# Taylor linear attention: the state with features on partitions, the output with tokens on partitions

**Profile.** The page is one execution under the profiler, slowest core; times in us unless marked ns, Lnnn a source line. Parts: engine busy times, 40 slices in busy tenths (PEclk is TensorE's granted clock), DMA queues, the critical chain, the costliest instruction groups (busy, mean ns, idle before and its releaser), DMA issues.

```text
span 735.8 us, 16151 instructions
## 1 busy us (share of the span) xinstructions
PE 566.6 (77%) x4430; PEld 458.6 (62%) x4431; DVE 426.2 (58%) x1285; ACT 261.0 (35%) x657; POOL 373.4 (51%) x455
## 2 busy tenths in 40 slices
PE   0056769999997779997999998899996672588870
PEld 0055256666766568896889887677784441477760
DVE  5756696777774336664566665366776631266650
ACT  0011235655563124443444444354442130222210
POOL 5623487777770430018771200577651677077773
PEclk9985579999999989999999999799998775699985
DMA  7998915544540484459765543212200632554410
GB/s 225 337 284 269 282 47 141 125 120 124 154 99 1 70 307 131 134 138 299 224 179 143 150 128 115 86 53 80 71 18 1 242 136 106 138 149 130 133 33 0
DMA packets 126765, 103.07 MB, mean 140 GB/s; under 512 B 10213, under 2 KB 115842, under 8 KB 125936
## 3 DMA queue, kind: packets, MB, share of 16 engines
q10 hardware_dynamic: 58480, 37.39, 18.1%
q1 hardware_dynamic: 54608, 35.00, 16.8%
q0 software_dynamic: 13648, 30.32, 13.2%
HBM read 49.82 MB, written 48.58 MB: 134 GB/s over the span
## 4 chain that ended last, share of the span: by engine, by line
PE 47%; DVE 15%; issue 11%; DMA 10%; POOL 8%; ACT 4%; ACTq 1%; DVEq 1%; SPq 0%; POOLq 0%
PE psum L1333 8%; PE psum L1366 7%; POOL out L522 5%; DVE arena L310 4%; DMA rows<-slots 4%; PE psum L1222 4%; POOL slots_f L515 3%; PE psum L1315 3%; DMA stage<-token_rows 3%; PE psum L1415 3%; PE psum L1348 3%; PE psum L1231 2%; PE psum L1332 2%; PE psum L1205 2%; DVE path L601 2%
## 5 line engine op out<-in xcount | busy, mean ns | idle before, releaser
L455 POOL DMA_INDIRECT slots<-token_rows,dest x96 | 106.0, 1105 | 36.9 <-issue 29.0
L1333 PE MATMUL psum<-arena,leaf_place 128*128 x504 | 116.6, 316 | 0.4
L1366 PE MATMUL psum<-arena,leaf_place 128*128 x504 | 116.8, 316 | 0.0
L459 POOL DMA_INDIRECT sort_then_gather<-sorted_out,dest x64 | 60.5, 945 | 84.4 <-DMA sorted_out<-leaf_place 54.5
L1315 PE MATMUL psum<-eye,rows 128*128 128x128 f32 x252 | 70.3, 285 | 31.4 <-DMA rows<-slots_f 19.9
L1366 PEld LDWEIGHTS psum<-arena,leaf_place 128*128 128x128 f32 x504 | 80.0, 200 | 4.7
L1333 PEld LDWEIGHTS psum<-arena,leaf_place 128*128 128x128 f32 x504 | 79.8, 198 | 4.8
L522 POOL DMA_INDIRECT out<-leaf_place,arena x63 | 61.9, 983 | 36.1 <-DVE leaf_place L762 18.1
L310 DVE TENSOR_TENSOR arena<-arena 128x480 f32<-128x480 f32 (+14 forms) x210 | 72.4, 423 | 11.1 <-ACT arena L940 10.8
L742 DVE TENSOR_SCALAR low<-psum 128x21 bf16<-128x21 f32 x84 | 15.5, 185 | 96.3 <-PE psum L1333 96.1
L1348 PE MATMUL psum<-eye,leaf_place 128*128 128x128 f32 x252 | 70.2, 282 | 0.0
(11 more groups left out here) (200 smaller groups left out, 1234.9 us busy)
## 6 DMA issues: line engine op xcount, KB each, us to landing
rows<-slots SPq DMA_DIRECT2D x63, 192.0 KB
sorted_out<-leaf_place ACTq DMA_DIRECT2D x63, 192.0 KB
slots_f<-unused_row ACTq DMA_DIRECT2D x6, 1349.2 KB, 9.8
slots<-unused_row ACTq DMA_DIRECT2D x8, 1008.0 KB
arena<-in_w POOLq DMA_DIRECT2D x16, 272.0 KB, 5.7
arena<-in_w POOLq DMA_DIRECT2D x16, 256.0 KB, 5.7
arena<-slots_f SPq DMA_DIRECT2D x21, 193.5 KB
slots<-unused_row ACTq DMA_DIRECT2D x1, 4032.0 KB
```

Source lines behind the costliest of these rows:

```text
L455: pool.indirect_dma_start(slots[r], bass.IndirectOffsetOnAxis(ap=dest[:, t, r:r + 1], axis=0), xn_all[:, t, :], None).then_inc(scattered[r ...
L459: pool.indirect_dma_start(to, None, sorted_out[r], bass.IndirectOffsetOnAxis(ap=at[:, tile, r % QKV:r % QKV + 1], axis=0)).then_inc(done, 16)
L1333: last = T.matmul(to, rowsT[b][:, t * P:(t + 1) * P], w1_v[:, bass.ds(g * COLS, COLS)], start=False, stop=True)
L1366: last = T.matmul(to, hidT[b][:, t * P:(t + 1) * P], w2_v[:, bass.ds(g * D, D)], start=False, stop=True)
```

**Timings so far.**

| what | value |
|---|---|
| time, median of 3 runs | 737.22 us (734.47 to 739.44) |
| profiled execution, time and span | 737.45 us, 735.8 us |
| TensorE busy over the span | 566.6 us (77%) |
| TensorE weight loads busy | 458.6 us (62%) |
| VectorE busy | 426.2 us (58%) |
| ScalarE busy | 261.0 us (35%) |
| GpSimd busy | 373.4 us (51%) |

**Computes.**

```python
def second_taylor_expansion(x):          # 16 -> 1 + 16 + 256 features
    x0 = jnp.ones(x.shape[:-1] + (1,), dtype=x.dtype)
    x2 = jnp.einsum('...i,...j->...ij', x, x) * 0.5 ** 0.5
    x2 = x2.reshape(x.shape[:-1] + (d * d,))
    return jnp.concatenate([x0, x, x2], axis=-1)
...
q = second_taylor_expansion(q * dh ** (-0.5))        # 8 heads of 16
k = second_taylor_expansion(k)
kv_state = jnp.einsum('bhnd,bhne->bhde', k, v)
k_sum = jnp.sum(k, axis=2)
den = jnp.einsum('bhnd,bhd->bhn', q, k_sum)
qk_inv = 1.0 / jnp.maximum(den, EPS)
out = jnp.einsum('bhnd,bhde->bhne', q, kv_state) * qk_inv[..., None]
return out.transpose(0, 2, 1, 3).reshape(b, n, h * dh) @ w_out
```

**Patch.** The key features become the stationary operand and the values the stream, so that the state comes out with features on partitions, for four heads at once; a mask keeps each feature's own head and holds the weight 0.5 of the squares. The transposed query features become the stationary operand of the output sums, so that the output comes out with tokens on partitions. The constant is one feature more of each head (153), and the values get a column of ones (17 per head). The transposes of the state and of the output, the copy of the transposed state and the addition of the constant are gone. The order of the turn changes on TensorE and VectorE.

```diff
-VCOLS = 32
-PACK = P // VCOLS
-HFEAT = PACK * FEAT
+VC = DH + 1
+PACK = 4
+HFEAT = PACK * FCOLS
 CHUNKS = -(-HFEAT // P)
...
+            sp.dma_start(head_mask.rearrange("p c e -> p (c e)"), own_head).then_inc(s["attn_w_in"], 16)
...
             def keep_state(i):
                 dve.wait_ge(s["t_state_acc"], i + 1)
-                dve.wait_ge(s["t_stateT_tr"], i)
-                dve.wait_ge(s["t_attnT"], i * 2)
-                acc = bank(3)[:, 0:2 * FCOLS].rearrange("p (s f) -> p s f", s=2)
-                for j in range(PACK):
-                    rows_j = slice(j * VCOLS, (j + 1) * VCOLS)
-                    V.tensor_tensor(state[rows_j, :, j * FEAT:(j + 1) * FEAT], acc[rows_j, :, 0:FEAT],
-                                    feat_weight[rows_j, :].unsqueeze(1).broadcast_to([VCOLS, 2, FEAT]), ALU.mult)
-                V.tensor_copy(state_one[:, :], acc[:, :, FEAT]).then_inc(s["t_state"], 1)
-
-            def add_constant(i, half):
-                ...
-                V.tensor_scalar_add(attnT[:, half, :], bank(4 + half), state_one[:, half:half + 1]).then_inc(s["t_attnT"], 1)
+                dve.wait_ge(s["t_out"], i * 2)
+                whole = HFEAT // P
+                rest = slice(0, HFEAT - whole * P)
+                for half in range(2):
+                    acc = bank(acc_banks(i)[half], CHUNKS * PACK * VC).rearrange("p (c e) -> p c e", c=CHUNKS)
+                    V.tensor_tensor(state[:, half, 0:whole, :], acc[:, 0:whole, :], head_mask[:, 0:whole, :], ALU.mult)
+                    last = V.tensor_tensor(state[rest, half, whole, :], acc[rest, whole, :], head_mask[rest, whole, :], ALU.mult)
+                last.then_inc(s["t_state"], 1)
...
             def taylor(i, first=False, last=False):
-                keep_state(i)
                 if not first:
                     over_weights(i - 1)
+                keep_state(i)
                 if not last:
                     key_products(dve, V, i + 1)
                 if not first:
                     add_to_x(i - 1)
-                add_constant(i, 0)
                 if not last:
                     query_products(dve, V, i + 1)
-                add_constant(i, 1)
...
-            def sum_keys(i, first):
+            def sum_keys(i):
...
                 for half in range(2):
-                    for t in range(TPB):
-                        for j in range(PACK):
-                            h = half * PACK + j
-                            last = T.matmul(bank(3)[VCOLS * j:VCOLS * (j + 1), half * FCOLS:(half + 1) * FCOLS],
-                                            v_pad[:, t, h, :], kfeat[:, t, h, :], start=t == 0, stop=t == TPB - 1)
-                last.then_inc(s["t_state_acc"], 1)
-
-            def state_t(i):
-                ...
+                    heads = slice(half * PACK, (half + 1) * PACK)
+                    to = bank(acc_banks(i)[half], CHUNKS * PACK * VC).rearrange("p (c e) -> p c e", c=CHUNKS)
                     for c in range(CHUNKS):
                         chunk = slice(c * P, min((c + 1) * P, HFEAT))
-                        ...
-                        last = T.matmul(bank(0)[0:chunk.stop - chunk.start, at:at + (heads.stop - heads.start) * VCOLS],
-                                        state[:, half, chunk], eye[:, heads.start * VCOLS:heads.stop * VCOLS], start=True,
-                                        stop=True)
-                last.then_inc(s["t_stateT_tr"], 1)
+                        for t in range(TPB):
+                            last = T.matmul(to[0:chunk.stop - chunk.start, c, :],
+                                            kfeat[:, t, heads, :].rearrange("p h f -> p (h f)")[:, chunk],
+                                            v_one[:, t, heads, :].rearrange("p h e -> p (h e)"), start=t == 0,
+                                            stop=t == TPB - 1)
+                last.then_inc(s["t_state_acc"], 1)
...
-            def sums(i, half, c):
-                ...
-                for j in range(PACK):
-                    f = featT[half][j + c]
-                    last = T.matmul(bank(4 + half)[VCOLS * j:VCOLS * (j + 1), :],
-                                    stateT[0:f.shape[0], half, 2 * j + c, :], f, start=c == 0,
-                                    stop=c == SPANS - 1)
+            def sums(i, half):
+                ...
+                for t in range(TPB):
+                    for c in range(CHUNKS):
+                        f = featT[half][c]
+                        last = T.matmul(bank(4 + half)[:, t * PACK * VC:(t + 1) * PACK * VC], f[:, t * P:(t + 1) * P],
+                                        state[0:f.shape[0], half, c, :], start=c == 0, stop=c == CHUNKS - 1)
                 last.then_inc(s["t_out"], 1)
-
-            def sums_back(i):
-                ...
...
                 if not (first and last):
-                    sum_keys(i, first)
+                    sum_keys(i)
                 if not last:
                     keys(i + 1)
-                if not first:
-                    sums_back(i - 1)
+                    queries(i + 1)
                 for n in range(2 * CHUNKS):
+                    if n == 1 and not first:
+                        attn_t(i - 1)
+                    if n == 4 and not first:
+                        project(i - 1)
+                    if n == 2 * CHUNKS - 2:
+                        sums(i, 0)
                     features_t(i, n, last)
-                    if n == 2:
-                        state_t(i)
-                    if n == 5:
-                        if not first:
-                            attn_t(i - 1)
-                        sums(i, 0, 0)
-                    if n == 6:
-                        sums(i, 0, 1)
-                    if n == 7 and not first:
-                        project(i - 1)
-                if not last:
-                    queries(i + 1)
-                sums(i, 1, 0)
-                sums(i, 1, 1)
+                sums(i, 1)
...
+def _own_head(dtype):
+
+    m = np.zeros((CHUNKS * P, PACK, VC), dtype)
+    for h in range(PACK):
+        m[h * FCOLS:(h + 1) * FCOLS, h] = 1
+        m[h * FCOLS + DH:h * FCOLS + 2 * DH, h] = 0.5
+    return m.reshape(CHUNKS, P, PACK * VC).transpose(1, 0, 2).reshape(P, -1)
```

More of the change, by code:

```diff
@@ L58, with build @@
 FCOLS = FEAT + 1
-VCOLS = 32
-PACK = P // VCOLS
-HFEAT = PACK * FEAT
+VC = DH + 1
+PACK = 4
+HFEAT = PACK * FCOLS
 CHUNKS = -(-HFEAT // P)
 EARLY = BATCH - 1
-SPANS = 2
-assert all((h * FEAT) // P == h and ((h + 1) * FEAT - 1) // P == h + 1 for h in range(PACK))
-def build(nc, x, w1, w2, bias, wroot, nbroot, wqkv, gamma, wout, out):
+def build(nc, x, w1, w2, bias, wroot, nbroot, own_head, wqkv, gamma, wout, out):
     def sb(name, shape, dt=FP32):
@@ L139, in build @@
     W_COLS = GROUPS * (COLS + D) + (GROUPS * D + COLS) // 2
-    KEPT_COLS = TPB * HEADS * VCOLS + 2 * HFEAT + 2 * SPANS * P + FEAT
+    KEPT_COLS = TPB * HEADS * VC + 3 * CHUNKS * PACK * VC
     arena = [sb("arena_0", [P, W_COLS]), sb("arena_1", [P, W_COLS + TILES * D + KEPT_COLS])]
@@ L162, in build @@
     kfeat = cut(TPB * HEADS * FCOLS).rearrange("p (t h f) -> p t h f", t=TPB, h=HEADS)
-    qfeat = cut(TPB * HEADS * FEAT).rearrange("p (t h f) -> p t h f", t=TPB, h=HEADS)
+    qfeat = cut(TPB * HEADS * FCOLS).rearrange("p (t h f) -> p t h f", t=TPB, h=HEADS)
     featT = [[stageT[1][:, :], stage[1][:, :, :].rearrange("p t d -> p (t d)")] if half == 0 else [] for half in range(2)]
@@ L169, in build @@
     cut_at[0] = W_COLS + TILES * D
[L170 to L174, removed]
+    v_one = cut(TPB * HEADS * VC).rearrange("p (t h e) -> p t h e", t=TPB, h=HEADS)
+    state = cut(2 * CHUNKS * PACK * VC).rearrange("p (s c e) -> p s c e", s=2, c=CHUNKS)
+    head_mask = cut(CHUNKS * PACK * VC).rearrange("p (c e) -> p c e", c=CHUNKS)
     xn_late = sb("xn_late", [P, TPB, D])
     batch_scale = sb("batch_scale", [P, TPB])
-    state_one = sb("state_one", [P, 2])
     den = sb("den", [P, TPB * HEADS])
@@ L219, in build @@
                  for n in range(PARTS)]
-    attnT = leaf_place[:, 0:2 * SEQ].rearrange("p (s n) -> p s n", s=2)
     attn = leaf_place[:, 2 * SEQ:3 * SEQ].rearrange("p (t n) -> p t n", t=TPB)
@@ L239, in build @@
         "t_qsquares", "t_qfeat",
-        "t_qtr", "t_featT", "t_state_acc", "t_state", "t_stateT_tr", "t_stateT", "t_out", "t_attnT", "t_back", "t_attn",
+        "t_qtr", "t_featT", "t_state_acc", "t_state", "t_out", "t_attn",
         "t_attn_tr", "t_attn_T", "t_proj", "t_added",
@@ L295, in link, with acc_banks @@
         return mark
+    def acc_banks(i):
+        return range(0, 6, 3) if i is EARLY else range(6, 8)
     def key_products(eng, engine, i):
@@ L421, in _ @@
             nc.gpsimd.memset(prefix_f[:, 0, :], 0.0).then_inc(s["consts"], 1)
-            step(nc.gpsimd.memset(v_pad, 0.0))
-            nc.gpsimd.memset(v_pad[:, :, :, DH:DH + 1], 1.0).then_inc(s["consts"], 1)
+            nc.gpsimd.memset(v_one[:, :, :, DH:VC], 1.0).then_inc(s["consts"], 1)
```

(119 more changed lines are left out.)

**Outcome.** The kernel now needs 9.8% more time.

The changed kernel takes 807.1 us, median of four runs (804.59 to 815.16); the kernel before took 735.97 us over four runs (734.47 to 739.44). The ratio is 1.0978, 95% interval 1.0889 to 1.1067: it is slower by 71 us. Executions far above the fastest of the same kernel are left out of every comparison.

A forecast was written before the change was run, and what follows sets the result against it. TensorE's work was taken to set the turn, with a little waiting on VectorE and ScalarE. Five turns at 7.5 plus two at 6 is 49.5 us, the eighth batch 2 more: 737 + 51 = 788 us, range 768 to 805.

The forecast's parts named there:

- the main mechanism: Taylor-stage turn on TensorE: 9.6 us of work removed, 16.5 us of passes with 128-column stationary operands added, net 6.9 us more.
- The price of a pass: Both new sums on TensorE: 0.103 us a pass, read from the state's transposes; eighty passes 8.3 us, twice a turn 16.5.
- The waiting: Around the feature transposes, which lose the work put between them: about 1 us more TensorE waiting a turn.
- Five turns: Taylor-stage loop turns other than the first and last: each predicted 7.5 us longer.
- the term of the first turn: First loop turn of the Taylor stage: 6 us more, as first and last turns gain back about 1 us of latency.
- The last turn: Last loop turn of the Taylor stage: 6 us more, after about 1 us of latency gained back.
- The eighth batch: Batch beside the last sort: its key sums, ahead of that sort, may show 2 us more.
- The strongest way to the other side: Both sums: loads hide behind streams at about 0.05 us a pass, 8 us added for 9.6 removed, 722 us; faster 6%.

**Why the prediction missed its range.**

The prediction was 788 us, 768 to 805, slower by over 1% with 89%. The measured time is 807.1 us: the direction and the main mechanism were right, the size was 19 us short.

**The main cause of the outcome is the stationary side.** Each batch's two sums became 160 fp32 passes, each of which loads 128 stationary columns (100 in one of five in the key sums) and streams only 68. On the chain of a turn they take 8.51 + 4.42 + 4.68 = 17.6 us, in place of 2.2 + 2.06 + 3.94 + 1.09 = 9.3 us of key sums, state transposes, output sums and output transposes, and a loop turn went from 20.26 to 28.39 us. With 64 stationary columns and the count of passes, the stream and the order the same, the turn fell to 21.21 us; with 128 streamed columns in place of 68 in the output sums, forty passes grew by only 0.05 us. With the values made stationary again for the key sums alone, and the transposes of the state behind them, the kernel took 767.0 us: their orientation is worth 40 us. The other 31 us, of the output sums and the new order, were not separated by a run.

The Trainium skill, "TensorE: Matmul & The Clock Gate", section "LDWEIGHTS (loading the stationary operand)", puts a load's time by its columns alone, not by the rows summed over, which for 128 columns comes to an estimate of 107 ns. The trace agrees at full clock: at a granted clock of 1.00 a pass took 106 ns in the key sums, where one in five loads 100 columns, and 111 to 117 ns in the output sums; at 0.50 the key sums' passes took 207 ns (16.56 us over 80). The Trainium skill, "TensorEngine Tiling (Array Packing)", section "When to Use Tiling", advises making a small streamed operand (up to 64 columns) the stationary one, in column tiles. A head's values, 17 columns with the ones, are such an operand: the kernel before held them stationary, in four tiles, and the change streams those of four heads at once. The runs agree: put back for the key sums, with 17 columns in four tiles, 64 passes took 2.21 us, and 2.09 us of transposes behind them, against 8.51.

**The price of a pass** was read from the state's transposes as 0.103 us, 16.5 us a turn. It measured 0.106 in the key sums and 0.111 to 0.117 in the output sums, 1.1 us a turn more. That step held nearly.

**The waiting** that was added for the feature transposes, about 1 us a turn, did not come: TensorE's idle time in a turn went from 1.17 to 1.34 us. Five turns were put at 37.5 us more and took 41.0. That this came so near is in part luck, since the waiting stood in for passes that cost 8.3 us net a turn and not 6.9. The sum has a slip besides: its own 6.9 and 1 us are 7.9 a turn, not 7.5, and added up as they stand (five turns at 7.9, two at 6.9, and 2) they give 792 us.

**The step that failed is the term of the first turn**, which the prediction put at 6 us more, like the last turn. It took 16.7 us more. The step took its pass price from full clock, and what the old key sums did at the same place was left out: they began at a clock of 0.50, which was at 1.00 within 4 us. The row it read hid this: 17.5 us over seven turns was taken as 2.5 us each, where the first took 3.83 us and the later ones 2.2 to 2.3. The new key sums began at 0.50 too, ran all 80 passes there in 16.56 us, and the clock rose only afterwards, at about 120 us. With products added ahead, and the clock at 1.00 before they began, they took 8.75 us and the turn 28.2 us: the clock cost the first turn 9 us, and the dearer passes the other 7.5. Without those 9 us the time would by estimate have been 798 us, inside the range. The last turn, put at 6 us, took only 2.3 more.

**The eighth batch** was put at 2 us; behind the step of VectorE ahead of the last sort 7 us were lost. Its key sums lie ahead of the last sort on TensorE. VectorE's counts ended at 639.9 us, but the sort's first product waited until 648.8, behind 14.57 us of key sums whose clock fell to 0.50 about 2 us after they began. At full clock their 8.5 us would by estimate have ended 2.8 us behind the counts, so the 2 us of the prediction lacked the fall of the clock. The clock had fallen there in the kernel before too, but the old key sums, 3.96 us long, were hidden behind the counts. With the values stationary again the key sums took 3.95 us, with 64 stationary columns 4.95 us, and both times they were hidden.

**Not in the sum:** the stage began 2.0 us later, and 2.0 us came back between the stage and the last sort; no run tells what moved either. The first may be no more than spread, as the four experiments' stages began anywhere from 97.8 to 102.3 us.

**The strongest way to the other side**, a kernel made faster because the loads hide behind the streams at 0.05 us a pass, fell with the run that streamed 128 columns in place of 68 in the output sums: it is the stream that is hidden, not the load, and even with 64 stationary columns a pass of the key sums took 0.061 us.

**What to carry to other kernels.**

Count a product by both operands: with fp32 and few streamed columns, as here, the columns that are made stationary are the price, and a removed transpose of 1 to 2 us doesn't pay for 80 loads of up to 128 columns. Put the small operand on the stationary side and split it over column groups, even if that asks for a transpose behind it, as it did in the key sums. When a change alters what TensorE does where its clock is low, take the price of the new work at the low clock from the rows, and look when the clock rose within the old work; a mean over all turns hides the turn in which it was low.

**What the runs showed of the hardware that was not expected.**

- A busy TensorE at half clock need not speed up. The new key sums ran for 16.56 us at a granted clock of 0.50 with TensorE busy 2.00 of 2 us in each window of the trace but the first, and for 16.56 us again at the start of the runs with 64 stationary columns from the second batch on and with 128 streamed columns. The old ones, begun at the same clock, were at 1.00 after 4 us; in the run that turned the key sums back the clock rose just behind them, nearly 5 us after they began.
- The clock can fall in the midst of work without a gap. In the run whose added products raised the first turn's clock, it fell from 1.00 to 0.51 at 152 us, in an output sum that had run for 2.7 us without a gap, stayed at 0.50 for some 23 us, and was back at 1.00 at 176, at the end of the products of the next keys. That stretch cost the two turns it lies in 11 us.
- The fall in the eighth batch does not belong to the new key sums: it came as the old ones began in the kernel before (0.50 from 576 us) and in the run that turned the key sums back. Ahead of it TensorE had been busy for only 0.68 of 2 us (572 to 574 us, and 630 to 632 in the changed kernel); but with 64 stationary columns the clock stayed at 1.00 through the key sums after a like lull. What makes the clock fall stays open.
- Transfers are neither needed nor enough for such a fall. A transfer of 288 GB/s began in the same microsecond as the one at 152 us; but in the kernel before the eighth batch's clock fell in the microsecond from 575 us (0.90) with no transfer at all, and the changed kernel passed 279 GB/s from 192 to 194 us at 1.00.
- The changed kernel's executions spread over 10.6 us, those of the kernel before over 5. The mean granted clock of the four goes from 0.903 in the fastest to 0.881 in the slowest, which agrees with more or longer stretches at half clock; that such stretches make the spread is not shown.
